# Grouped attention: the causal mask in 32x32 triangles and block rows, and the output projection in another place of the order

## The edit

Before, four matmuls of 128 rows and 256 columns put the whole mask into the four banks. After, `triangles` puts the mask only into the four 32x32 blocks on the diagonal of each 128x128 block: four matmuls of 32 rows, 32 columns of weights and 2 x 32 columns of data per bank, 16 for a call of `attend`, each on the tile of the array at its block. What lies above these blocks is masked by rows that ride along: in Y in the shift's matmul, whose stationary operand and whose shiftT get four more rows to a group (turn_shifts gets a fourth matmul for them), in X by a new 32-row matmul of 256 columns per bank. `project(s - 2)` moves from the second place between the `attend` calls to the fourth, behind `turn_shifts`, and VectorE's `add` moves with it, one iteration later and ahead of the maxima. The weights that are loaded at the start grow by 510 columns of 128 floats, and GpSimd copies three pieces of them to bf16.

```diff
--- before.py
+++ after.py
@@ -1668,6 +1668,7 @@
         yl, total = sb("yl", [P, 2, 2 * L]), sb("total", [P, 2, 2 * L])
         ylT = sb("ylT", [P, 2, 2 * L])
         shift_rows = sb("shift_rows", [P, 2, P], BF16)
+        later_keys, later_blocks = sb("later_keys", [P, P], BF16), sb("later_blocks", [P, P], BF16)
         ps = core.psum
         X, Y = [ps[:, i, :] for i in range(2)], [ps[:, 2 + i, :] for i in range(2)]
         X2, Y2 = ps[:, 0:2, 0:ROW], ps[:, 2:4, 0:ROW]
@@ -1691,9 +1692,9 @@
         @block.gpsimd
         def _(pool):
             pool.memset(stack[:, :, :, 16:32], 0.0)
-            for t in range(2):
-                last = pool.tensor_copy(shift_rows[:, t, :], core.col("gqa_rows")[:, t:t + 1].broadcast_to([P, P]))
-            last.then_inc(built, 1)
+            pool.tensor_copy(later_keys[:, :], core.col("later_keys"))
+            pool.tensor_copy(later_blocks[:, :], core.col("later_blocks"))
+            pool.tensor_copy(shift_rows[:, :, :].rearrange("p t n -> p (t n)"), core.col("gqa_rows")).then_inc(built, 1)
 
         @block.vector
         def _(dve):
@@ -1740,6 +1741,8 @@
             for s in range(B + 3):
                 for i in range(UNITS):
                     unit = UNITS * (s + 1) + i + 2
+                    if i == 0 and 0 <= s - 3 < B:
+                        add(s - 3)
                     if unit < UNITS * B:
                         maxima(unit // UNITS, unit % UNITS)
                         if unit % UNITS == UNITS - 1:
@@ -1749,8 +1752,6 @@
                     if i == 0 and 0 <= s - 2 < B:
                         invert(s - 2, 3)
                         scale(s - 2)
-                    if i == 2 and 0 <= s - 2 < B:
-                        add(s - 2)
 
         @block.scalar
         def _(act):
@@ -1854,13 +1855,22 @@
                 reach(pe, stacked, n + 1)
                 reach(pe, kv_sb, min(n + LEAD, B))
                 for i, half in enumerate((0, 1, 1)):
-                    last = pe.matmul(front[:, i * P:(i + 1) * P], stack[:, half].rearrange("p r c -> p (r c)"),
-                                     core.identb[:, :], start=True, stop=True)
-                last.then_inc(shift_ps, 1)
+                    pe.matmul(front[:, i * P:(i + 1) * P], stack[:, half].rearrange("p r c -> p (r c)"),
+                              core.identb[:, :], start=(i == 0), stop=(i == 1), skip_group_check=True)
+                pe.matmul(diagonals(front), later_blocks[:, :], core.identb[:, None, :].broadcast_to([P, 2, P]),
+                          start=False, stop=True, skip_group_check=True).then_inc(shift_ps, 1)
 
             def diagonals(bank):
                 at = bank[:, 0:P]
                 return bass.AP(at.tensor, at.offset, [list(at.ap[0]), [2 * P, 2], [1, P]])
+
+            def triangles(bank, left, right):
+                for b in range(4):
+                    block = slice(32 * b, 32 * b + 32)
+                    at = bank[block, 32 * b:32 * b + 32]
+                    pe.matmul(bass.AP(at.tensor, at.offset, [list(at.ap[0]), [2 * P, 2], [1, 32]]),
+                              left[block, block], right[block, None, block].broadcast_to([32, 2, 32]),
+                              start=True, stop=False, skip_group_check=True)
 
             def attend(unit, n_p, u):
                 n_s, u_s = unit // UNITS, unit % UNITS
@@ -1870,19 +1880,19 @@
                     reach(pe, kv_sb, n_s + 1)
                     reach(pe, maxed, unit)
                     for i in range(2):
-                        pe.matmul(diagonals(X[i]), core.identb[:, :], core.causal[:, None, :].broadcast_to([P, 2, P]),
-                                  start=True, stop=False, skip_group_check=True)
+                        triangles(X[i], core.identb, core.causal)
                 if probs:
                     t_p, p_p = prob_unit(u)
                     reach(pe, shift_sb, n_p + 1)
                     reach(pe, expd, UNITS * n_p + u)
                     for i in range(2):
-                        pe.matmul(diagonals(Y[i]), core.causal[:, :], core.identb[:, None, :].broadcast_to([P, 2, P]),
-                                  start=True, stop=False, skip_group_check=True)
+                        triangles(Y[i], core.causal, core.identb)
                 rows = [slice(32 * r, 32 * r + 32) for r in range(4)]
                 for i in range(2):
                     if scores:
                         r = rows[2 * p + i]
+                        pe.matmul(diagonals(X[i]), shift_rows[r, 0, :], later_keys[r, None, :].broadcast_to([32, 2, P]),
+                                  start=False, stop=False, skip_group_check=True)
                         pe.matmul(X[i][:, 0:P], q[r, n_s % KV, t, 0:P], kv[r, n_s % KV, 0:P],
                                   start=False, stop=False, skip_group_check=True)
                     if probs:
@@ -1953,18 +1963,18 @@
                             weigh(s - 1, 1)
                         if ahead:
                             turn_x(s + LEAD)
-                    if i == 1:
-                        if here(s - 2):
-                            project(s - 2)
-                        if ahead:
-                            queries(s + LEAD)
+                    if i == 1 and ahead:
+                        queries(s + LEAD)
                     if i == 2:
                         if here(s):
                             weigh(s, 0)
                         if ahead:
                             keys_values(s + LEAD)
-                    if i == 3 and s + 1 < B:
-                        turn_shifts(s + 1)
+                    if i == 3:
+                        if s + 1 < B:
+                            turn_shifts(s + 1)
+                        if here(s - 2):
+                            project(s - 2)
 
 
 def build(nc, dram, B, wcols):
@@ -2067,7 +2077,14 @@
     put("wk_down", np.tile(wk, (1, 1, 2, 1)).reshape(C, P))
     row = np.arange(P)
     index = 4 * np.arange(2)[None, :] + row[:, None] // 32
-    put("gqa_rows", ((row[:, None] % 32 == index) | (row[:, None] % 32 == 8 + index)).astype(np.float32))
+    block = row[None, :] // 32
+    own_block = (row[:, None] % 32 == 16 + block).astype(np.float32)
+    heads = (row[:, None] % 32 == index) | (row[:, None] % 32 == 8 + index)
+    put("gqa_rows", np.concatenate([heads[:, t:t + 1] + own_block for t in range(2)], 1))
+    nth = row[:, None] % 32 - 16
+    put("later_keys", np.where((nth >= 0) & (nth < 4) & (block > nth), -1e30, 0.0))
+    nth = row[None, :] % 32 - 16
+    put("later_blocks", np.where((nth >= 0) & (nth < 4) & (row[:, None] // 32 < nth), -1e30, 0.0))
     put("wv_down", i["L1_attn_b_wv_down"])
 
     put("causal", np.where(np.arange(P)[:, None] >= np.arange(P)[None, :], 0.0, -1e30))
```

## The computation

```python
q = (x @ wq).reshape(Bq, Tq, N_KV, N_REP, HEAD_DIM)
k_lat = (x @ wk_down).reshape(Bq, Tq, N_KV, D_LAT)
v_lat = (x @ wv_down).reshape(Bq, Tq, N_KV, D_LAT)
k = jnp.einsum('bkhl,ld->bkhd', k_lat, wk_up)
v = jnp.einsum('bkhl,ld->bkhd', v_lat, wv_up)
scores = jnp.einsum('bqhrd,bkhd->bhrqk', q, k) * scale
causal = jnp.tril(jnp.ones((Tq, Tq), dtype=bool))
scores = jnp.where(causal, scores, jnp.finfo(scores.dtype).min)
probs = jax.nn.softmax(scores, axis=-1)
y = jnp.einsum('bhrqk,bkhd->bqhrd', probs, v)
y = y.reshape(Bq, Tq, N_HEADS * HEAD_DIM)
return y @ wo
```

## Baseline

| | |
|---|---|
| time, median of 3 | 2182.61 us (2181.95 to 2184.99) |
| the profiled execution: its time | 2181.93 us |
| its span | 2180.0 us |
| TensorE busy over the span | 1734.6 us (80%) |
| VectorE busy | 1483.8 us (68%) |
| ScalarE busy | 1063.7 us (49%) |
| masks of X, from first to last | 1626.6 to 2039.9 us |
| TensorE in one sample of this stage | 12.02 of 12.90 us busy, granted clock 1.00 |

### One profiled run, no edit

How to read it: one execution, slowest core, us unless ns; L and a number is a source line. 1 busy time by engine, 2 the same in 40 slices (tenths; PEclk the granted TensorE clock), 3 DMA queues, 4 the chain that set the end, 5 groups by cost and what they waited for, 6 DMA issues and landing times. The chain is left out here.

```text
span 2180.0 us, 41023 instructions
## 1 busy us (share of the span) xinstructions
PE 1734.6 (80%) x15249; PEld 1180.9 (54%) x15249; DVE 1483.8 (68%) x3124; ACT 1063.7 (49%) x1831; POOL 162.9 (7%) x246
## 2 busy tenths in 40 slices
PE   3899995666666888666666699887968999999788
PEld 2444443544554666445555455446745777766566
DVE  7455554899994888689999433457734777777655
ACT  1788885555544222145554100225843555555377
POOL 2000000000002333200000011530000000000000
PEclk9999997888887999878888799998968999999989
DMA  5000000000000000000010200880000000000001
GB/s 191 2 2 2 2 2 1 0 0 0 0 0 1 1 1 1 1 10 29 31 32 29 92 0 0 283 268 1 0 0 1 2 2 2 2 2 2 1 29 48
DMA packets 60196, 58.63 MB, mean 27 GB/s; under 512 B 1936, under 2 KB 59536, under 8 KB 59664
## 3 DMA queue, kind: packets, MB, share of 16 engines
q1 hardware_dynamic: 60048, 56.56, 8.1%
HBM read 47.77 MB, written 8.78 MB: 26 GB/s over the span
## 5 line engine op out<-in xcount | busy, mean ns | idle before, releaser
L634 ACT ACTIVATE spike_w<-banks 128x1024 f32<-128x1024 f32 x256 | 244.7, 1025 | 44.5 <-PE banks L669 43.4
L942 PE MATMUL banks<-weights,fp_xq 128*128 128x128 f32 x128 | 35.7, 433 | 188.5 <-DVE fp_xq L762 188.5
L1706 DVE TENSOR_REDUCE gqa_nmx<-banks 128x2 f32<-128x256 f32 x128 | 54.4, 425 | 149.7 <-PE banks L1895 149.7
L1786 ACT ACTIVATE gqa_pr<-banks 128x768 f32<-128x768 f32 x128 | 103.9, 811 | 93.4 <-PE banks L1906 88.6
L683 PE MATMUL banks<-spike_w,spike_vp 128*32 128x256 f32 x2048 | 137.9, 387 | 3.1 <-ACT spike_w L634 1.4
L950 PE MATMUL banks<-wguT,fp_xqT 128*128 128x352 f32 x256 | 126.9, 585 | 7.3 <-DVEq L828 3.8
L1346 PE MATMUL banks<-taps_w,hyena_xnT 128*128 128x384 f32 x384 | 131.1, 492 | 0.0
L1537 DVE SCALAR_TENSOR_TENSOR ternary_hl<-banks,ternary_hr 128x512 fp32r<-128x512 f32 x128 | 86.2, 691 | 64.2 <-ACT ternary_hr L1576 64.1
L942 PEld LDWEIGHTS banks<-weights,fp_xq 128*128 128x128 f32 x128 | 22.9, 216 | 195.5 <-DVE fp_xq L762 195.5
L1720 DVE RECIPROCAL gqa_total<-gqa_total 128x128 f32<-128x128 f32 x128 | 119.9, 941 | 7.7 <-ACT gqa_total L1792 7.7
L151 DVE BATCH_NORM_STATS2 st<-x 128x6 f32<-128x128 f32 (+1 forms) x512 | 110.0, 280 | 6.9 <-DMA x<-scratch 3.6
(11 more groups left out here) (257 smaller groups left out, 4398.8 us busy)
## 6 DMA issues: line engine op xcount, KB each, us to landing
hyena_toep<-filters SPq DMA_DIRECT2D x64, 512.0 KB, 8.8
x<-in_x SPq DMA_DIRECT2D x4, 1024.0 KB, 14.5
scratch<-x SPq DMA_DIRECT2D x16, 256.0 KB, 2.1
x<-scratch SPq DMA_DIRECT2D x16, 256.0 KB, 2.8
out<-x SPq DMA_DIRECT2D x16, 256.0 KB, 2.3
raw_weights<-in_wr SPq DMA_DIRECT2D x1, 2400.0 KB, 17.3
raw_weights<-in_wr SPq DMA_DIRECT2D x1, 1187.5 KB, 12.1
weights<-in_wf SPq DMA_DIRECT2D x1, 1096.5 KB, 7.1
```

The lines of the kernel that those rows point to most:

```text
L634: act.activation(w[:, u % RING, 2 * half:2 * half + 2, :, :].rearrange("p g m n -> p (g m n)"), banks_of(u, half).rearrange("p a n -> p (a ...
L1786: act.activation(pr[:, n % 2, u], Y2, ACT.Exp).then_inc(expd, 1)
```

## Measured

New time over old: 0.9781, so faster.

The changed kernel takes 2136.58 us in the median of 4 runs (2132.76 to 2138.15), against 2183.65 us for the kernel before on the same chip (4 runs). The ratio is 0.9781, with a 95% interval from 0.977 to 0.9793: 47 us less.

A forecast was written before the change was run, and what follows sets the result against it. TensorE was taken to bound the stage. Savings of 0.35 + 0.82 - 0.0 = 1.15 us a sample, taken as 0.9, times 31 give 28 us, less 1 to 2 us: 2156 us, range 2140 to 2175.

The forecast's parts named there:

- TensorE bounds the stage, and its idle time sits at the fourth place in front of the masks: Grouped attention: TensorE busy 12.02 of 12.90 us a sample; at the fourth place masks wait 0.88 us for VectorE's maxima.
- Moving the projection sheds 0.65 us at the second place and costs 0.2 us at the fourth: Second place: masks start at 1758.35, not 1758.99; fourth: projection ends about 1752.65, past the masks' 1752.50, which triangles give back.
- the reason for the limit: Second place: without the projection, masks could start near 1758.0, but maxima end at 1758.21, plus an estimated 0.15 us hand-over.
- The forecast end of the projection: Fourth place: the moved projection ends at about 1752.65, past the 1752.50 at which the masks start now, costing 0.2 us.
- The mask falls from 0.52 to 0.35 us, and a call saves 0.17 us: First mask to first product, with weight loads and one more tile change; about 0.17 us per call, 0.35 at first and third places.
- The feared 0.8 us for a mask: Strongest counter-case: 32 short instructions bound by issue, tile changes drain the array; 35 us more, 2205 us; slower had chance 0.08.
- The new 32-row matmul in X hides: In X's masking: the new matmul should hide, as the scores' row groups have less to do than the shifted scores'.
- The sum is 1.15 us a sample, of which I take 0.9: Whole stage: 0.35 + 0.82 - 0.0 = 1.15 us of 12.90 per sample, taken as 0.9; 31 samples give 28 us.
- The discount: Grouped attention's sum: 1.15 us a sample cut to 0.9, since overlapping matmuls leave less than they promise.
- The longer weights and GpSimd's copies give back 1 to 2 us: Weights and their GpSimd copies: the added length and copies cost 1 to 2 us of the 28 us gain.

## Review

### Why the change gave 47 us, and the prediction only 27

The main cause of the measured 47 us is the grouped attention, whose 31 steady samples take 364.2 us in place of 402.1, 37.9 us less. Two parts of the change make it, and they add up. With only the projection moved the samples took 17.4 us less and the kernel 2166.83 us; with only the triangles, block rows and new columns they took 20.0 us less and the kernel 2153.93 us. A further 5 to 10 us come from the Hyena stage, for a reason that the change never aimed at: the 510 new columns of weights shift `toep`, the tile into which that stage's transfers land, from 32 bytes past a multiple of 256 to a multiple of 256. The kernel before with 510 unread columns took 2175.44 us against 2183.62, and with only a filler, an unused tile that puts `toep` there, 2173.7 us against 2183.8; the changed kernel with the tile taken off the multiple took 2141.8 us, 5.2 us more than without the filler.

Point by point (a place is one of the four gaps between the calls of `attend`; the projection stood in the second and now stands in the fourth):

- *TensorE bounds the stage, and its idle time sits at the fourth place in front of the masks.* Right: with only the projection moved there, idle time over the 31 samples fell from 29.2 to 9.1 us; with only the triangles it was 24.9 us, and with both 7.8 us.
- *Moving the projection sheds 0.65 us at the second place and costs 0.2 us at the fourth.* The first half was right. With the move alone the second place took 2.69 us in place of 3.32, and the reason for the limit held: the mask starts 0.15 us after the maxima end. The cost at the fourth place didn't come: with the move alone it took 2.68 us, as before. The forecast end of the projection fits a start where the record of the three transposes ends, 0.34 us after their start; it started 0.18 us after it (1750.31 to 1750.49), and from the transposes to the mask 1.22 us passed in both kernels. Over all samples the move gave 0.56 us a sample.
- *The mask falls from 0.52 to 0.35 us, and a call saves 0.17 us.* The saving was right: with only the triangles the four stretches of a sample were 0.15 to 0.18 us shorter. It is made up otherwise than was thought. From the first mask matmul to the first 32-row matmul pass 0.22 to 0.33 us, and at the first place 0.09 us of that gain goes back ahead of the mask, where the step from the transposes to the first triangle took 0.37 us in place of 0.28. The Trainium skill, in "TensorEngine Tiling (Array Packing)", section Key Properties, says that a change of the tiling mode drains the engine. The longer step ahead of the triangles fits that, but the rows don't show by themselves that it is a drain. The feared 0.8 us for a mask, with 16 loads and 16 matmuls bound by issue, didn't come.
- *The new 32-row matmul in X hides.* Almost: from the first 32-row matmul of a call to what follows the call there were 0.94 us (1753.02 to 1753.96) and there are 0.98 us (1750.44 to 1751.42). 0.04 us a call is given back.
- *The sum is 1.15 us a sample, of which I take 0.9.* This is the step of the stage that failed. The terms come to 1.17, against 1.22 us measured. In the sample read place by place they miss at the fourth alone, where 0.11 us was gained and nothing forecast. The discount, for overlap between matmuls and with no row behind it, was wrong. 31 times 1.22 less 31 times 0.9 is 10 us of the miss.
- *The longer weights and GpSimd's copies give back 1 to 2 us.* Wrong: no such cost shows. The transfer of the weights takes 7.8 us from issue to landing in place of 7.1, and yet the first matmul of the feed-forward stage at L942 starts at 360.5 us in both kernels. And from GpSimd's clearing of `stack`, ahead of its copies, to the first copy of the maxima pass 33.5 us (1602.4 to 1635.9), where it was 34.5.
- *Nothing outside the stage was counted.* This is the other step that failed. Of what the longer weights do, only their transfer was priced, not that every later tile moves to other addresses; in the Hyena loop, whose transfers bound it, that was worth 8.5 us (92.9 to 84.4).

10 us, 8.5 us and about 1.5 us come to 20 us, and between the predicted 2156 us and the measured 2136.58 us lie 19.4 us. The Hyena term is the loosest of them: it is the loop in the trace, while the whole kernel gained or lost 5 to 10 us by it.

### What to carry to other kernels

When a small change widens or adds a resident tile, list which later tiles that transfers write will move, and look at where they start; a stage that waits for its transfers can gain or lose several us with no line of it changed, and a kernel of unread columns tells this apart from the change itself. Fill idle time in front of a wait with work from a place that has no wait, and price the move by what the emptied place then waits for, not by the idle time that is filled. Where the rows of two timelines give a sum place by place, don't shrink it without a row that says why: the range is the place for doubt.

### What the runs showed of the hardware

The start of the destination tile set the rate of these DMAs from HBM, in pieces of 1 KB and with the DMA engines full. With `toep` at byte 189728 of each partition, 32 past a multiple of 256, the loop moved 348 GB/s and a transfer of 512 KB landed in 8.8 us; at 189952, a multiple of 256, it was 383 GB/s and 7.9 us. The same pair of rates came at 191776 and at 191744 in the changed kernel. TensorE's waits for these transfers show it too, between 1375 and 1455 us in the records of the kernel before and of the one with the filler alone (engine, line, waited for: us in total, times, longest):

```profile
PE banks L1392 <- DMA hyena_toep<-filters: 13.0, 47, 0.5
```

```profile
PE banks L1393 <- DMA hyena_toep<-filters: 4.2, 14, 1.2
```

Which of the starts that are no multiple of 256 are slow, and how slow, stays open: only 32 past was run. The Trainium skill, in "DMA: Bandwidth & Descriptors", section How a descriptor splits into AXI transactions, says of a read that doesn't start 256B-aligned that its first transaction starts at the 256 B boundary below. By that rule a piece of 1024 bytes at 32 past a boundary would take 5 transactions in place of 4 and 33 beats in place of 32. An estimate by the beats would be 3% and one by the transactions 20% of the rate. The runs here show 9% (348 of 383 GB/s), and with the writes' side moved: the filler changes nothing in HBM, and the pieces read there start 4 bytes further from one partition to the next in every kernel, so hardly any starts on a multiple of 256. That the same splitting is at work on the writes' side is argued, not shown.
